# A quarter of the SBUF-to-SBUF transfers of each batch issued by ScalarE

### What is the reference?

```python
scores = jnp.einsum('bhqd,bhkd->bhqk', q, k) * scale
scores = jnp.where(causal[None, None], -jnp.inf, scores)
probs = jax.nn.softmax(scores.astype(jnp.float32), axis=-1).astype(q.dtype)
attn = jnp.einsum('bhqk,bhkd->bhqd', probs, v)
...
out = attn.transpose(0, 2, 1, 3).reshape(b, s, NH * D_V) @ W_o
```

### What was edited?

For each batch SP issues the three transfers per source group that lie on the diagonals s = b, b+1 and b+2 (mod 4), diagonal by diagonal. ACT issues the four of the last diagonal, s = b+3, on its own queue: after its exponentials of unit 6 for batch 0, of unit 10 for batch 1, and of unit 2 of the next pair for batch 2. It waits for the same semaphores as SP. The loop of ACT over pairs is unrolled by two. At units 2 and 10 the four issues stand ahead of ACT's other work of the unit.

```diff
--- before.py
+++ after.py
@@ -63,6 +63,8 @@
 SLOT = 2 * BLOCKS * 32
 ROOM = 4 * SLOT
 TURN_LAG = 2
+ACT_TURN = 3
+MOVE_AT = {6: 0, 10: 1, 2: 2}
 MERGED = 4
 STACK = 72
 
@@ -385,8 +387,9 @@
             def spread_keys(g, parity, j):
 
                 src, dst = stage[j], pT[(parity + j) % 2]
-                for b in range(4):
-                    for s in range(4):
+                for turn in range(ACT_TURN):
+                    for b in range(4):
+                        s = (b + turn) % 4
                         sp.dma_start(dst[32 * s:32 * s + 32, b * SLOT:(b + 1) * SLOT],
                                      src[32 * b:32 * b + 32, s * SLOT:(s + 1) * SLOT]).then_inc(landed[j], 16)
 
@@ -701,7 +704,22 @@
                                bias=negmax[:, u % 3, h:h + 1],
                                accum_out=sums[:, qt // GT, qt % GT, h:h + 1]).then_inc(probs_ready, 1)
 
-            def body(g):
+            def spread_last(g, parity, j):
+
+                act.wait_ge(staged, UNITS * g + 4 * (j + 1))
+                if j == 0 and not (isinstance(g, int) and g == 0):
+                    act.wait_ge(middle_done, g)
+                if j == 1:
+                    act.wait_ge(c_full, cr.n if isinstance(g, int) and g == 0 else c_group(g - 1, 1) + 1)
+                if j == 2:
+                    act.wait_ge(c_full, c_group(g, 0) + 1)
+                src, dst = stage[j], pT[(parity + j) % 2]
+                for b in range(4):
+                    s = (b + ACT_TURN) % 4
+                    act.dma_start(dst[32 * s:32 * s + 32, b * SLOT:(b + 1) * SLOT],
+                                  src[32 * b:32 * b + 32, s * SLOT:(s + 1) * SLOT]).then_inc(landed[j], 16)
+
+            def body(g, parity):
                 first = isinstance(g, int) and g == 0
                 last = isinstance(g, int) and g == PAIRS - 1
                 for u in range(UNITS):
@@ -710,6 +728,10 @@
                         act.wait_ge(landed[BATCH[u]], 256 * g)
                     for h in UNIT[u][1]:
                         exponential(u, h)
+                    if MOVE_AT.get(u) in (0, 1):
+                        spread_last(g, parity, MOVE_AT[u])
+                    elif u in MOVE_AT and not first:
+                        spread_last(g - 1, 1 - parity, MOVE_AT[u])
                     if first and u in OWN_AT:
                         h = OWN_AT[u]
                         query_copy(rotation(0, h, 1), h, 1, len(M_ORDER) + h)
@@ -733,10 +755,12 @@
                     if u == SUMS_AT[0]:
                         drain((M, m_full, m_free, m_count(g, ("sums", 0))), rT[:, 0, :], lambda bank: bank[:, :])
 
-            body(0)
-            with act.Fori(1, PAIRS - 1) as g:
-                body(g)
-            body(PAIRS - 1)
+            body(0, 0)
+            with act.Fori(0, PAIRS // 2 - 1) as i:
+                body(2 * i + 1, 1)
+                body(2 * i + 2, 0)
+            body(PAIRS - 1, 1)
+            spread_last(PAIRS - 1, 1, 2)
             for c in range(2):
                 high_weights(c, wexp_again)
             drain((M, m_full, m_free, m_count(PAIRS - 1, ("last", 1))), rT[:, 1, :], lambda bank: bank[:, :])
```

### What did one profiled run look like?

The page is one execution under the profiler, slowest core; times in us unless marked ns, Lnnn a source line. Parts: engine busy times, 40 slices in busy tenths (PEclk is TensorE's granted clock), DMA queues, the critical chain, the costliest instruction groups (busy, mean ns, idle before and its releaser), DMA issues.

```text
span 478.1 us, 7463 instructions
## 1 busy us (share of the span) xinstructions
PE 430.6 (90%) x2412; PEld 323.3 (68%) x2412; DVE 315.4 (66%) x603; ACT 228.6 (48%) x478; POOL 213.4 (45%) x183
## 2 busy tenths in 40 slices
PE   7899999959497998998998989989989499999997
PEld 6687885458365676675766765767666368888885
DVE  4999993611357767668577677686788713359886
ACT  4410115554375567766676677666765403313000
POOL 2130042673675558477577584776751035202000
PEclk9899999976799999999999999999999879999999
DMA  8905030000024756767766667666667974000001
GB/s 283 419 14 153 2 112 1 0 1 0 2 68 109 167 139 157 166 152 165 166 150 163 160 157 167 157 158 163 152 157 198 271 169 99 0 2 0 23 29 38
DMA packets 24592, 56.06 MB, mean 117 GB/s; under 512 B 7536, under 2 KB 10104, under 8 KB 24184
## 3 DMA queue, kind: packets, MB, share of 16 engines
q1 hardware_dynamic: 24568, 55.76, 45.1%
HBM read 13.79 MB, written 1.05 MB: 31 GB/s over the span
## 4 chain that ended last, share of the span: by engine, by line
PE 67%; DVE 12%; SPq 7%; ACT 6%; issue 3%; POOL 2%; DMA 1%; ACTq 0%; DVEq 0%; POOLq 0%
PE C L1086 11%; SPq L390 6%; PE S L1145 6%; PE S L809 5%; PE S L811 5%; PE S L810 5%; PE S L1048 5%; PE S L1055 4%; PE S L1056 4%; PE S L1057 4%; DVE x L1256 3%; PE M L1015 2%; PE S L907 1%; PE S L932 1%; ACT room L699 1%
## 5 line engine op out<-in xcount | busy, mean ns | idle before, releaser
L699 ACT ACTIVATE room<-S,negmax 128x256 f32<-128x256 f32 (+7 forms) x128 | 94.4, 740 | 90.0 <-DVE negmax L1409 63.4
L1409 DVE TENSOR_REDUCE negmax<-S 128x1 f32<-128x640 f32 (+3 forms) x64 | 65.0, 1015 | 58.2 <-PE S L1060 58.1
L1399 DVE STREAM_TRANSPOSE room<-room 128x768 f32<-128x768 f32 (+4 forms) x96 | 92.5, 965 | 0.0
L1086 PE MATMUL C<-room,values 128*64 128x256 f32 (+3 forms) x608 | 69.4, 380 | 8.6 <-DMA room<-room 8.6
L484 POOL TENSOR_TENSOR turned<-qT,cos_room 64x512 f32<-64x512 f32 x32 | 41.0, 1282 | 65.5 <-ACT swapped L661 65.4
L1256 DVE SCALAR_TENSOR_TENSOR x<-S,wts,x 128x256 f32<-128x256 f32 x128 | 61.9, 484 | 8.0 <-PE S L811 4.0
L1086 PEld LDWEIGHTS C<-room,values 128*64 128x64 f32 x608 | 41.0, 139 | 33.5 <-issue 9.3
L809 PE MATMUL S<-whi,xhi 128*128 128x512 f32 x128 | 52.1, 407 | 0.6 <-DVE x L1256 0.5
L811 PE MATMUL S<-whi,xlo 128*128 128x512 f32 x128 | 51.2, 400 | 0.0
L810 PE MATMUL S<-wlo,xhi 128*128 128x512 f32 x128 | 51.2, 400 | 0.0
L1055 PE MATMUL S<-k_hi,q_hi 128*128 128x512 f32 (+3 forms) x128 | 49.2, 384 | 0.0
(11 more groups left out here) (175 smaller groups left out, 748.0 us busy)
## 6 DMA issues: line engine op xcount, KB each, us to landing
room<-room SPq DMA_DIRECT2D x384, 104.0 KB, 2.2
wq_room<-in_expert_w SPq DMA_DIRECT2D x8, 512.0 KB, 5.9
room<-in_W_qc SPq DMA_DIRECT2D x1, 2048.0 KB, 11.8
room<-in_W_o SPq DMA_DIRECT2D x1, 2048.0 KB, 18.7
x<-in_x SPq DMA_DIRECT2D x4, 256.0 KB, 3.7
wq_room<-in_W_qr SPq DMA_DIRECT2D x1, 1024.0 KB, 5.9
ctxT<-in_W_idx SPq DMA_DIRECT2D x1, 1024.0 KB, 4.8
out<-x SPq DMA_DIRECT2D x3, 256.0 KB, 2.1
```

Of the source, the lines that this page charges most:

```text
L699: act.activation(slots(stage[j])[:, :, h, at:at + w, :].rearrange("p a k n -> p k a n"), S[u % 3][:, from_col:from_col + w * P].rearrange( ...
L1086: mm = pe.matmul(cols[64 * h:64 * h + 64, t0:t0 + (count - 1) * out_step + 1:out_step, :], values[:, kt, :], blocks.rearrange("p a t n -> ...
L1399: dve.transpose(out=blocks, in_=blocks).then_inc(staged, 1)
L1409: dve.tensor_reduce(negmax[:, u % 3, h:h + 1], S[u % 3][:, 0:w], AX.X, ALU.max, negate=True).then_inc(negmax_ready, 1)
```

### What were the times without the change?

| what | value |
|---|---|
| time, median of 3 executions | 482.88 us (479.35 to 483.77) |
| time of the profiled execution | 479.83 us |
| its span in the trace | 478.1 us |
| busy: PE, DVE, ACT, POOL (GpSimd) | 430.6, 315.4, 228.6, 213.4 us |
| the 384 transfers `room<-room` | 104.0 KB each, 2.2 us median from issue to landing |
| chain that ended last | PE 67%, DVE 12%, SP's queue 7%, ACT 6% of the span |

### Faster or slower?

Change in run time: +1.4%.

| | before | after |
|---|---|---|
| median of 4 executions | 481.12 us (478.88 to 483.77) | 488.17 us (487.20 to 490.09) |
| ratio | | 1.0144, 95% interval 1.0095 to 1.0194 |
| profiled execution, its span | 479.83, 478.1 us | 487.20, 485.5 us |

What follows compares the result with a forecast made beforehand. TensorE was taken to bound the middle pairs and SyncE's issuing to limit the last pair. 482.9 + 12 - 7 gave about 488 us; since issues may overlap more than assumed, the forecast was 487 us, range 475 to 493.

Steps and rivals of the forecast that it cites:

- 6 x 2 = 12 us in the middle pairs: Pairs 1 to 6, unit 2: ScalarE's four issues push rT and TensorE's query projection back about 2 us each, 12 us lost.
- About 7 us back in the last pair: Last pair: 12 issues instead of 16 on SyncE take away nearly all of TensorE's 8.6 us of transfer waits, 7 us gained.
- about 2.4 us per batch, three batches deep: SyncE's queue, batches 1 and 2 of pair 6 and batch 0 of pair 7: four issues fewer each, about 7 us.
- Nothing later in a pair gives it back: Pairs 1 to 6: the 12 us stay lost, since TensorE's other waits hang on its own progress.
- The way to the other side: An issue costs ScalarE far less than SyncE's row shows; only the end's gain is left, 476 us; faster by over 1%: 0.30.

### Why was the prediction right?

The prediction was 487 us; 488.17 us was measured, slower by 1.4% (interval 0.95 to 1.94%). That the two lie 1 us apart is partly luck. The forecast started from a median of 482.9 us and added 4; measured are 7 us on top of 481.12. Both terms of the sum were off, and the lower starting point made up for some of it. The direction and the two places, a loss in each middle pair and a gain in the last one, were as forecast.

The kernel works the 16 heads in eight pairs, 0 to 7, and moves the exponentials of a pair in three batches of 16 transfers within SBUF. The change gives four of each 16 from SyncE to ScalarE.

**The main cause.** ScalarE's sequencer works its program in order, and an issue holds it for 615 ns (median of 96; SyncE's takes 595). The four issues after unit 2 stand ahead of the cast of q_hi and of the copy of rT, which empties the single PSUM buffer M that the next query projection needs. So TensorE's wait ahead of that projection grew from 0.16 to 0.19 us to 1.74 to 1.85 us in five of the pairs 1 to 6 and to 2.99 us in pair 1, and the six middle pairs from 192.36 to 205.52 us. With the same issues moved behind that copy, they took 192.35 us again, and the kernel 479.83 us. With only the four issues after unit 2 on ScalarE, a third of the issues, the kernel took 493.81 us. And with no transfer on ScalarE, but four small copies in that place, the kernel took 492.56 us and the projection waited 1.64 us. The issues after units 6 and 10 are free: with these alone the middle pairs took 192.34 us, and the kernel 481.89 us.

**"6 x 2 = 12 us in the middle pairs": right, with its size in two parts.** The step is that four issues push the projection back by about 2 us in each of six pairs. Measured are 13.2 us. TensorE's idle time grew by 10.0 us, 1.6 to 2.0 us a pair; the estimate of 2 was a little high. The rest, 3.2 us, is longer busy time, which the prediction hadn't seen: in two of the six pairs the clock fell behind the longer wait. The granted clock was 0.59 in the stretch from 303.5 to 307.7 us, so most of it ran at the 1.2 GHz level, and one 512-column matmul of the projection followed another after 0.43 us instead of 0.23.

**"About 7 us back in the last pair": right in its mechanism, too large.** Measured are 4.9 us, and of TensorE's 8.6 us of waits for transfers 3.8 are left. The term that was mis-sized is "about 2.4 us per batch, three batches deep". SyncE is through with batches 1 and 2 of pair 6 earlier, so the four loads of the expert weights start 4.86 us earlier in the pair, which is 2.4 for each. But batch 0 of the last pair can be issued only once VectorE has transposed its source, 14.2 us into the pair, so its first issue came only 3.8 us earlier. Its twelve issues then took 2.6 us less than sixteen, and 1.6 us of that were lost again on the way to landing (5.5 us from the last issue instead of 3.9): 3.8 + 2.6 - 1.6 = 4.9, with the rounding. That batch shares the DMA engines with the loads, whose share is 0.97 to 1.04 there. The prediction named the sharing and took off next to nothing for it, and didn't have the wait for the source. With the loads moved behind batch 0 the median time to landing of SyncE's transfers of that batch was 2.4 us instead of 5.5, but the kernel took 487.49 us, because GpSimd then waits 10.2 us for the loads in the expert layer. Alone, the diagonal order of the transfers gave no gain: 483.09 us against 481.33, ratio 1.0009 with an interval of 0.9971 to 1.0046.

**"Nothing later in a pair gives it back": right.** The pairs that ran at full clock took 33.63 to 33.72 us instead of 32.06: they lost 1.6 to 1.7 us, all of the added wait.

**The way to the other side** was that an issue costs ScalarE far less than SyncE's row shows, as its queued work runs on meanwhile. Half of that is so: the first issue begins while the last exponentials are still running, and so of 2.5 us of issues 1.55 show up as idle time. The rest stands behind the issues in the program, and the cast began 0.16 us after the last of them ended.

Sum of the trace: +13.2 - 4.9 - 0.9 (what lies before and behind) = +7.4 us of span.

What is not explained: the part ahead of pair 1 took 158.2 to 162.5 us from profile to profile. The kernel before and the one with the four small copies differ only behind it, and took 158.5 and 161.6. Why the clock fell in two of six equal pairs and not in the others stays open too. With the four small copies the traces hold 8.5 us in the middle pairs and 1.2 in the last one, but the medians differ by 11.4; the remainder was not followed up.

### What carries over to other kernels?

A transfer issued by a compute engine costs that engine's sequencer the whole issue time, here 0.6 us each, and the page's busy time doesn't show it. So the question is not how idle the engine is on average (ScalarE was at 48%), but which instruction stands next in its program: behind the copy that TensorE waits for, and at the two other places where it had time to spare, the issues were free. Ahead of that copy they cost TensorE 10.0 us of idle time in six pairs, about two thirds of the 14.8 us that the 24 issues last.

Taking issues off a full queue helps up to the point where the next transfer's source isn't ready, or where the DMA engines themselves are full. Look at their share in the stretch that sets the end before counting on it.

### What did the runs show of the hardware?

- ScalarE's sequencer issues transfers ahead of its data path. In the kernel with the issues behind the copy of rT, the first issue begins at 229.12 us, before the cast and the copy that stand ahead of it in the program:

```profile
228.92 0.57 ACT L702 ACTIVATE room<-S,negmax 128x384 f32<-128x384 f32 x1
229.12 0.53 ACTq L719 DMA_DIRECT2D room<-room  x1
...
229.48 0.61 ACT L740 CAST q_hi<-qT 128x512 fp32r<-128x512 f32 x1
229.68 0.61 ACTq L719 DMA_DIRECT2D room<-room  x1
229.99 0.59 ACT L581 COPY rT<-M 128x512 f32<-128x512 f32 x1
```

- A wait of TensorE of about 2 us was followed by a fall of the clock in some pairs and not in others. Of two waits of 1.85 us with the change one was followed by a fall (pair 5) and one was not (pair 3). With the expert loads moved as well, a wait of 1.85 us in pair 3 was followed by one. With only batch 2 on ScalarE, waits of 2.05 to 2.22 us were followed by none in pairs 3 to 6, and the one of 2.55 us in pair 1 was. What decides it, no run here shows.
- With both queues issuing, a transfer took longer from issue to landing (2.8 us on SyncE's queue and 3.2 on ScalarE's, against 2.2 with one). That had no cost to the middle pairs: behind the copy, with 2.7 and 3.2 us, they took 192.35 us.
